# A transformer layer on eight cores: the second half rewritten, first x transposed on TensorE, part of the shared gate/up between the latent steps

### What is the reference?

```python
qkv = x @ qkv_w + qkv_b                      # x (1, 16384, 1024)
local = _local_attention(heads(q), heads(k), heads(v))
pooled = x.reshape(B, nlat, chunk, D).mean(axis=2)          # 64 latent tokens
rq = x @ rq_w + rq_b                         # 4 latent heads of 64
rk, rv = jnp.split(pooled @ rkv_w + rkv_b, 2, axis=-1)
lattn = jax.nn.softmax(jnp.where(lat_allowed, rq @ rk.T * lscale, NEG), axis=-1)
remote = (lattn @ rv) @ rout_w + rout_b
gate = jax.nn.sigmoid(local @ gl_w + remote_h @ gr_w)
mixed = gate * local + (1.0 - gate) * remote_h
x = _layernorm(x + mixed @ out_w + out_b)
# mixture of experts: C = 1024, 16 experts of 256, shared part of 2048
shared_out = jax.nn.silu(xf @ shared_gate_w.T) * (xf @ shared_up_w.T) @ shared_down_w.T
topk_idx, w, _ = _route(xf, router_w, correction_bias)      # 4 of 16 experts, 2 of 4 groups
routed = sum over the 4 experts: w * (silu(xf @ gate_w[e]) * (xf @ up_w[e])) @ down_w[e]
x = _layernorm(x + shared_out + routed)
```

### Which lines change?

The functions `phase1` and `ffn` are written anew, with other scratch tensors and another layout of the weights in the inputs; `phase0` changes at its start.

- `phase0`: the first 512 tokens and the halo are transposed by TensorE and copied by ScalarE; x is loaded in four parts and the first weights in two.
- `phase1`: the latent step handles two 128-token tiles with all four heads at once, through block-diagonal `rk_bd` and `rv_bd`; the mask is added by a matmul; the 16 gates of a chunk come from one accumulation. In step s of six run the latent part of chunk s, the output projection, layer norm, transposes and router logits of chunk s-1, and, in steps 2 to 4, eight groups of shared gate/up of chunk s-2, whose silu is made from tanh. GpSimd adds the output bias and casts the weights of experts 8 to 15 and the shared down weights to bf16 in memory.
- `ffn`: the other 40 groups run first; their hidden values go to memory. The routing also inverts the slot table, so that an expert tile gathers its token rows by an indirect DMA in place of the scatter. Gate, up and down weights of all experts lie in one resident tensor, read at a dynamic address through 12 views. All 16 tiles of shared down run at the end, each with its combination and the second norm.

```diff
@@ phase0, first x
+        def first_turns(lo, hi):
+            for b in range(lo, hi):
+                tt, h = divmod(b, 2)
+                if b < 8 and h == 0:
+                    e.wait_ge(s_x0[tt], 16)
+                if b >= 2:
+                    e.wait_ge(x0_ev, b - 1)
+                src = xown[:, tt, :] if b < 8 else xhalo
+                for j in range(4):
+                    f = 4 * h + j
+                    m = e.transpose(ps_bt[b % 2][:, j * 128:(j + 1) * 128], src[:, f * 128:(f + 1) * 128],
+                                    ident[:])
+                m.then_inc(x0_mm, 1)
@@ sync_p0
-        turn(0)
-        e.wait_ge(s_halo, 16)
-        e.dma_start_transpose(out=xfmh, in_=xhalo).then_inc(s_xfmh, 16)
@@ phase1, the order on TensorE
-        for c in range(4):
-            n = GEN_CHUNK * c
-            for qt in range(4):
...
+        for s in range(6):
+            A, B = s < 4, 1 <= s < 5
+            F = 2 <= s < 5
+            c, T0 = s, 4 * (s - 1)
+            if A:
+                lat_scores(c, 0)
+                lat_scores(c, 1)
+            if s >= 2:
+                turns(T0 - 1)
+            if B:
+                outs(T0)
+            if A:
+                lat_turns(c)
+                lat_values(c)
+            if B:
+                outs(T0 + 1)
+            if s >= 2:
+                logits(T0 - 1)
+            if F:
+                gate_up(s, 0)
+            if A:
+                remotes(c, 0, 4)
+            if B:
+                turns(T0)
+            if F:
+                gate_up(s, 1)
...
@@ phase1, gate/up between the steps
+        def gate_up(s, j):
+            n = NF * (s - 2) + j
...
+            x = slice(512 * (s - 2), 512 * (s - 1))
+            if n >= 1:
+                e.wait_ge(fgu_ok, n)
+            for cc in range(8):
+                m = e.matmul(ps_fg[:], k.gu[:, j, 0, cc, :], k.y1fm[:, cc, x], start=(cc == 0), stop=(cc == 7))
+            m.then_inc(fg_mm, 1)
+            if n >= 1:
+                e.wait_ge(fh_ok, n)
+            for cc in range(8):
+                m = e.matmul(ps_fu[:], k.gu[:, j, 1, cc, :], k.y1fm[:, cc, x], start=(cc == 0), stop=(cc == 7))
+            m.then_inc(fu_mm, 1)
+        def hidden(s, j):
...
+            e.scalar_tensor_tensor(out=fgu[:], in0=fth[:], scalar=1.0, in1=ps_fg[:], op0=OP.add,
+                                   op1=OP.mult).then_inc(fgu_ok, 1)
@@ ffn, x of an expert tile and its weights
-                e.indirect_dma_start(out=d["xs_sp"], in_=y1bf[:, T, :],
-                                     out_offset=bass.IndirectOffsetOnAxis(
-                                         ap=t["slotu"][:, kk, T:T + 1], axis=0),
-                                     in_offset=None).then_inc(s_scat, 16)
+        def gather(i):
+            if i >= 3:
+                e.wait_ge(xt_mm, i - 2)
+            e.indirect_dma_start(out=xr[i % 3][:], out_offset=None, in_=d["y1b_sp"],
+                                 in_offset=bass.IndirectOffsetOnAxis(ap=tok[:, i:i + 1], axis=0)
+                                 ).then_inc(s_xr[i % 3], 16)
+        def load_base(i):
+            reg = e.alloc_register(f"tile_expert{i}")
+            e.reg_load(reg, teo[0:1, i:i + 1])
+            base[i] = e.snap(reg, min_val=0, max_val=15 * 6144)
+            e.free_register(reg)
+        def expert_matmul(out, x, i, at, start, stop):
+            off = base[i]
+            m = e.matmul(out, x, wxs[at // 512][:, bass.DynSlice(off, 512)], start=start, stop=stop)
+            e.free_register(e.lower_val(off * 2 + (W0 + 2 * at)))
+            return m
@@ ffn, expert gate/up and down
-            for c in range(8):
-                o = off + 512 * c
-                m = e.matmul(ps[i % 2][:], xT[:, i % 2, c, :], flat[:, bass.DynSlice(o, 512)],
-                             start=(c == 0), stop=(c == 7))
-                if c > 0:
-                    e.free_register(e.lower_val(o))
-                e.free_register(e.lower_val(o * 2))
-                e.free_register(e.lower_val(o * 2 + W_OFF))
+            for c in range(8):
+                m = expert_matmul(ps[i % 2][:], xT[:, i % 2, c, :], i, 512 * c, c == 0, c == 7)
-                    m = e.matmul(ps[2 + nh][:], hT[:, i % 2, c, :],
-                                 dwb[:, i % 4, c * 1024 + nh * 512:c * 1024 + nh * 512 + 512],
-                                 start=(c == 0), stop=(c == 1))
+                    m = expert_matmul(ps[2 + nh][:], hT[:, i % 2, c, :], i, 4096 + c * 1024 + nh * 512,
+                                      c == 0, c == 1)
@@ ffn, the tail on TensorE
-        for b in range(2):
-            for j in range(16):
...
-                gate_up(32 + 16 * b + j, lambda c: y1fm[:, c, b * 512:(b + 1) * 512])
+        for T in range(16):
+            e.wait_ge(s_hsr[T % 4], 16 * (T // 4 + 1))
+            if T >= 2:
+                e.wait_ge(y2a, T - 1)
+            for nh in range(2):
+                for c in range(16):
+                    m = e.matmul(psd[T % 2][nh][:], hsr[:, T % 4, c, :], sdw[:, c, nh * 512:(nh + 1) * 512],
+                                 start=(c == 0), stop=(c == 15))
+            m.then_inc(sd_mm, 1)
```

More of the change, by code:

```diff
@@ L406, in evict @@
                 e.wait_ge(bias_ok, 1)
+            if c == 0 and j == 8:
+                e.wait_ge(bd_zero, 1)
             if j == 0 and c >= 2:
@@ L618, in phase1 @@
[L618 to L629, removed]
@@ new lines, in free_gen, with free_tr, lat_scores @@
+            if n >= 2:
+                a, v = GEN[n - 2]
+                if a:
+                    e.wait_ge(gen_act, a)
+                if v:
+                    e.wait_ge(gen_dve, v)
+        def free_tr(m):
+            if m >= 1:
+                e.wait_ge(tr_ev, m)
+        def lat_scores(c, p):
+            n = g_sc(c, p)
+            free_gen(n)
+            o = gen[n % 2]
+            mask = t["latmask"][:, 4 * c + 2 * p:4 * c + 2 * p + 2, :].unsqueeze(2).broadcast_to([128, 2, 4, 64])
+            e.matmul(o[:], t["ident"][:], mask, start=True, stop=False)
+            for q in range(2):
+                gq = 4 * c + 2 * p + q
+                for fh in range(2):
+                    m = e.matmul(o[:, 256 * q + 128 * fh:256 * q + 128 * fh + 128],
+                                 t["rq_sb"][:, fh, gq * 128:(gq + 1) * 128],
+                                 t["rk_bd"][:, fh].rearrange("p a b -> p (a b)"), start=False,
+                                 stop=(q == 1 and fh == 1))
+            m.then_inc(sc_mm, 1)
@@ new lines, in lat_values, with remotes @@
+        def lat_values(c):
+            e.wait_ge(tr_ev, tr_lat(c) + 1)
+            for fh in range(2):
+                n = g_pv(c, fh)
+                free_gen(n)
+                e.matmul(gen[n % 2][:], t["rv_bd"][:, fh].rearrange("p a b -> p (a b)"), lpT[:, fh, :],
+                         start=True, stop=True).then_inc(pv_mm, 1)
+        def remotes(c, lo, hi):
+            if lo == 0:
+                e.wait_ge(gen_act, GEN[g_pv(c, 1)][0])
+                if c == 0:
+                    e.wait_ge(k.s_routw, 16)
+            for of in range(lo, hi):
+                n = g_ro(c, of)
@@ L759, in tensor_p1, with gates @@
-            e.wait_ge(mix, 8 * (c + 1))
-            if c == 0:
+        def gates(c):
+            n = g_gz(c)
+            e.wait_ge(gen_act, GEN[g_ro(c, 7)][0])
+            e.wait_ge(s_lre[c % 2], 16 * (c // 2 + 1))
+            free_gen(n)
+            for f in range(8):
+                e.matmul(gen[n % 2][0:16, :], t["glgr"][:, f, :], localre[:, c % 2, f, :],
+                         start=(f == 0), stop=False)
+            for f in range(8):
+                m = e.matmul(gen[n % 2][0:16, :], t["glgr"][:, 8 + f, :], remote[:, f, :],
+                             start=False, stop=(f == 7))
+            m.then_inc(gz_mm, 1)
@@ L761, in tensor_p1, with reps, outs @@
+        def reps(c, lo, hi):
+            e.wait_ge(gen_act, GEN[g_gz(c)][0])
+            for f in range(lo, hi):
+                n = g_rep(c, f)
+                free_gen(n)
+                e.matmul(gen[n % 2][:], t["rep16"][:, f, :], tf_sb[:], start=True, stop=True
+                         ).then_inc(rep_mm, 1)
+        def outs(T):
+            b, mt = divmod(T, 4)
+            if mt == 0:
+                e.wait_ge(mix, 8 * (b + 1))
+            if T == 0:
                 e.wait_ge(k.s_outw, 16)
-            for mt in range(4):
-                if 4 * c + mt >= 1:
-                    e.wait_ge(y0, 4 * c + mt)
+            for nh in range(2):
+                if T >= 1:
+                    e.wait_ge(y0, 2 * T - 1 + nh)
@@ new lines, in logits @@
+        def logits(T):
+            e.wait_ge(tr_ev, tr_y1(T) + 1)
+            if T == 0:
+                e.wait_ge(k.s_routerw, 16)
+            for c in range(8):
+                m = e.matmul(k.ps_lg[:, T * 16:(T + 1) * 16], k.y1fm[:, c, T * 128:(T + 1) * 128],
+                             t["routerw"][:, c, :], start=(c == 0), stop=(c == 7))
```

(164 more changed lines are left out.)

1449 lines of the change are left out of this document (664 added, 785 removed).

### What does the profiler show before the change?

One profiled execution on the slowest core, in us unless ns is written; L12 is line 12 of the kernel. 1 busy time (PEld: TensorE's weight loads), 2 busy tenths in 40 slices (PEclk: granted clock), 3 DMA queues, 4 the chain that ended last, 5 costly groups with the idle time before them and its releaser, 6 DMA issues.

```text
span 1933.2 us, 25510 instructions; the slowest of 8 cores (1894.7 to 1933.2 us)
## 1 busy us (share of the span) xinstructions
PE 1227.3 (63%) x6631; PEld 528.3 (27%) x6631; DVE 771.4 (40%) x1836; ACT 571.8 (30%) x1409; POOL 306.2 (16%) x341
## 2 busy tenths in 40 slices
PE   0658999996034353625368714807999999647876
PEld 0323444443011111111234301303443444212332
DVE  3115767678133352525444400101322332126764
ACT  0205554646130212130352000002444444102432
POOL 1011111110500000000000472101222222113230
PEclk9978999999556575757599956958999999878988
DMA  9949686860799996011628759998999999977762
GB/s 158 144 74 158 108 147 107 130 110 2 207 270 252 174 140 137 33 55 45 244 98 183 264 213 143 215 164 238 311 312 298 299 311 308 296 262 239 250 204 91
DMA packets 180867, 357.31 MB, mean 185 GB/s; under 512 B 38848, under 2 KB 90624, under 8 KB 179072
## 3 DMA queue, kind: packets, MB, share of 16 engines
q0 software_dynamic: 95488, 178.43, 46.6%
q1 hardware_dynamic: 83808, 156.54, 24.3%
q10 hardware_dynamic: 1440, 20.71, 3.5%
HBM read 314.89 MB, written 131.33 MB: 231 GB/s over the span
## 4 chain that ended last, share of the span: by engine, by line
PE 23%; issue 10%; DVE 5%; POOL 4%; DMA 4%; DVEq 3%; SPq 2%; ACT 1%; another core or an unknown queue 1%; ACTq 0%; POOLq 0%
PE ps L1287 10%; PE ps L1315 4%; POOL xs_sp L1057 3%; PE ps L1231 2%; PE ps L1218 2%; PE tr L1267 2%; PE ps L1224 2%; SPq L1142 2%; DVEq L1682 1%; DVE hs L1478 1%; DVE rsum L1678 1%; DVE acc L1678 1%; POOL wexp L1064 1%; DMA wexp<-up_w 1%
## 5 line engine op out<-in xcount | busy, mean ns | idle before, releaser
L1287 PE MATMUL ps<-wexp,xT 128*128 x632 | 200.4, 380 | 57.4 <-DMA wexp<-up_w 52.9
L1224 PE MATMUL ps<-y1fm,suw 128*128 128x512 bf16 x512 | 129.0, 398 | 76.2 <-DVE hs L1478 58.2
L1218 PE MATMUL ps<-y1fm,sgw 128*128 128x512 bf16 x512 | 134.3, 410 | 59.9 <-issue 33.4
L432 ACT ACTIVATE p_b<-ps_sc,mn_sb 128x256 bf16<-128x256 f32 x256 | 119.0, 470 | 153.2 <-DVE mn_sb L516 153.2
L279 PE MATMUL ps_pr<-xfm,qkvw 128*128 128x512 bf16 x512 | 123.5, 390 | 62.7 <-DMA xfm<-xown 62.7
L1649 DVE TENSOR_TENSOR h<-sg,ps 128x256 bf16<-128x256 bf16 x79 | 33.2, 421 | 283.1 <-ACT sg L1422 283.1
L1231 PE MATMUL ps<-sdw,hs 128*128 128x512 bf16 x512 | 117.9, 395 | 34.2 <-DVE hs L1478 34.2
L1478 DVE TENSOR_TENSOR hs<-sgs,ps 128x512 bf16<-128x512 bf16 x64 | 43.5, 687 | 219.0 <-remote 83.3
L1084 POOL DMA_INDIRECT dwb<-dwbf_sp,dwi x79 | 74.1, 938 | 269.5 <-PE ps L1315 268.4
L516 DVE TENSOR_REDUCE mn_sb<-ps_sc 128x2 f32<-128x512 f32 x128 | 87.8, 686 | 72.3 <-PE ps_sc L326 70.6
L1375 ACT ACTIVATE sgs<-ps 128x512 bf16<-128x512 f32 x64 | 37.3, 596 | 258.6 <-remote 114.2
(11 more groups left out here) (204 smaller groups left out, 1940.6 us busy)
## 6 DMA issues: line engine op xcount, KB each, us to landing
ys_sp<-yb SPq DMA_DIRECT2D x79, 512.0 KB
ring<-x_all POOLq DMA_DIRECT2D x64, 512.0 KB, 6.7
xr<-xs_sp SPq DMA_DIRECT2D x79, 256.0 KB
xs_sp<-zero ACTq DMA_DIRECT2D x9, 2048.0 KB, 50.7
xres<-x_own SPq DMA_DIRECT2D x16, 512.0 KB, 34.2
dwbf_sp<-down_w POOLq DMA_DIRECT2D x16, 512.0 KB, 195.6
y_sp<-y0b SPq DMA_DIRECT2D x16, 512.0 KB, 6.7
y0t<-y_sp SPq DMA_DIRECT2D x16, 512.0 KB, 12.1
```

The source lines that it names most:

```text
L432: a = e.activation(out=p_b[:, G % 2, hh * 256:(hh + 1) * 256], in_=ps_sc[G % 2][:, hh * 256:(hh + 1) * 256], func=AF.Exp, bias=mn_sb[:, G ...
L1218: m = e.matmul(ps[n % 2][:], sgw[:, c, j * 128:(j + 1) * 128], x(c), start=(c == 0), stop=(c == 7))
L1224: m = e.matmul(ps[2 + n % 2][:], suw[:, c, j * 128:(j + 1) * 128], x(c), start=(c == 0), stop=(c == 7))
L1287: m = e.matmul(ps[i % 2][:], xT[:, i % 2, c, :], flat[:, bass.DynSlice(o, 512)], start=(c == 0), stop=(c == 7))
```

### What were the times without the change?

| What | Value |
| --- | --- |
| time, median of 3 runs | 1935.42 us (1933.34 to 1941.13) |
| profiled execution: time / span of the slowest core | 1934.77 us / 1933.2 us |
| busy: TensorE / VectorE / ScalarE / GpSimd | 1227.3 / 771.4 / 571.8 / 306.2 us |
| TensorE's wait for the first x (`ps_pr<-xfm,qkvw`, released by `DMA xfm<-xown`) | 62.7 us |
| TensorE busy in 100 to 350 us, clock | 209.95 of 250 us, 0.92 |
| TensorE busy in 680 to 760 us, clock | 35.32 of 80 us, 0.65 |
| TensorE busy in 1060 to 1160 us, clock | 44.85 of 100 us, 0.74 |
| TensorE busy in 1250 to 1550 us, clock, DMA | 221.68 of 300 us, 0.89, 269 GB/s |
| TensorE busy in 1750 to 1850 us, clock | 75.37 of 100 us, 0.90 |
| DMA from 1317 us to the end | 162.76 MB, 264 GB/s |

### What was predicted before the run?

The prediction saw a row of stages, each with its own limit, no single engine bounding the second half. Terms: 520 + 290 + 145 + 10 + 328 + 225 = 1518 us; forecast 1520 us, between 1430 and 1620 us.

### What happened to the run time?

Run time went down by 22.2%.

The kernel now takes 1507.24 us (median of 9 runs, 1501.28 to 1523.88) where the kernel before took 1934.38 us beside it: a ratio of 0.7781, 95% interval 0.7763 to 0.7800. The profiled execution took 1508.02 us.

What follows compares the result with a forecast made beforehand.

Steps and rivals of the forecast that it cites:

- the wait up to 1316.7 us: Between norm and expert tiles: first eight experts load under the 40 groups (145 us), so this wait goes; 10 us left.
- First x: Start of the kernel: TensorE's first x needs one small load and half the first weights; the front loses perhaps 25 us.
- the first half: Everything before the latent part: should end near 520 us.
- 45 to 75 us for a full step, about 290 us in all: Latent block with output projection, norm and 24 groups interleaved: VectorE and TensorE become the limits.
- The expert tiles: Expert stage: 4.15 us a tile, 328 us for 79 tiles, against 4.1 us a tile before.
- the removed gather and the simpler addresses: Expert tiles: the 512 KB weight gather goes, dynamic down matmuls need less address arithmetic each; 4.15 us a tile taken.
- The tail: Last 16 tiles after losing 32 gate/up groups: 3.5 MB each at 264 GB/s, 13 us a tile, 225 us with last store.
- The way to the slower side: Token gathers of some 26 us make a tile 8.6 us, crowded queues stretch latent steps: 1950 us; chance of slower 0.03.

### Why was the prediction right, and where its terms were not?

**The main cause.** The measured outcome, 427 us less, comes first of all from the expert weights: this stage gives 205 us. Before, GpSimd loaded them only behind the scatter of the token rows, and the first expert tile waited for all 16 experts, so 358 us lay between the norm and the first expert matmul (on core 0 TensorE did nothing for the last 119.52 us of them). After, it is 153 us, filled by 40 groups of shared gate/up at the full clock, and the first tile waits for six experts only. Two runs show it: with the loads of eight experts issued only after the groups, the new kernel took 1614.84 us in place of 1508.02 us (94 us more when the kernel before, which ran beside it, is taken as the measure), and its TensorE stood still for 115 us; without the scatter the old kernel was 62 us faster and this stage 68 us shorter. What waiting for fewer experts gives by itself was not run. The prediction said that the wait up to 1316.7 us would go and put 155 us for this stage. This step was right.

The second part of the gain, in the latent block, is not shown by a run that isolates it. With all 24 groups moved out the new block took 312 us where the old one took 447 us; the larger steps, their overlap with the output projection and the norm, and y0 that is no longer stored and reloaded changed together.

**First x.** The prediction gave 25 us to the front. With the DMA transposes put back alone the new kernel was 21 us slower (11 to 31 us), and the front itself is 21 us shorter than before, so the size was right. The base was not: the prediction let the first half end near 520 us, from 545 us, but on the slowest core before the latent part began at 497.8 us. It ends at 473.6 us after (median), 46 us before the forecast.

**The latent block.** "45 to 75 us for a full step, about 290 us in all" is the term that failed most: 355 us (367 us on the slowest core). Steps 1, 2 and 3 took 77, 86 and 99 us. The 24 groups alone are not the reason: with all of them moved out the block still took 312 us, and the step that has none takes 77 us. The prediction let a step last as long as its busiest engine; in that step TensorE is busy 39 and VectorE 35 of 77 us, at a clock of 0.70, and they wait for each other: over the whole block TensorE waits 63.9 us for VectorE's normalized rows alone, before it can transpose them. Part of it is a wait for the residual x. In step 1, after the timeline of GpSimd and VectorE:

```profile
566.76 2.34 POOL L725 TENSOR_TENSOR xres<-xres,outbrep 128x1024 f32<-128x1024 f32 x1 [59.65 <-DMA xres<-x_own]
...
569.34 1.29 DVE L1131 TENSOR_TENSOR y0b<-ps_out,xres 128x512 f32<-128x512 f32 x2 [19.74 <-POOL xres L725]
```

VectorE stood still for 19.74 us because x of that tile had been requested at 551.18 us and was there only at 566.76 us, while the queues were busy to 0.94. GpSimd's queue, which carries the casting of expert weights to memory in this block, took 69.0% of the queues' time in that step; whether x would come sooner without it was not tried. The rest of the 65 us I take for the latency of the steps; that is read from the trace and not tested. The prediction saw the interleaving as work at engine limits; it saves 43 us against the same groups behind the block, since half of their 83 us of matmuls fall into idle time.

**The expert tiles.** The prediction took 4.15 us for a tile, 328 us; the stage took 321 us. That was right for the wrong reason. The address in one register step frees the matmuls: with the old three steps alone put back, the stage grew to 432 us. Undisturbed, a tile takes 3.4 us. (The prediction's reading that the tiles before ended near 1647 us was early: the last down matmul starts at 1656.1 us.) The gain is given back at both ends, as the counts of stores in two stretches of 85 us, 1150 to 1235 and 1235 to 1320 us, show (count, size, median us to landing):

```profile
ys_sp<-yb SPq DMA_DIRECT2D x25, 512.0 KB, 3.5
```

```profile
ys_sp<-yb SPq DMA_DIRECT2D x18, 512.0 KB, 7.2
sdw<-sdb_sp SPq DMA_DIRECT2D x4, 1024.0 KB, 20.2
```

In the second stretch the loads for the tail share the queue with the stores, which land in 7.2 us instead of 3.5 us, and 18 tiles pass instead of 25. In the first 150 us the weights of the last five experts still arrive, and 36 tiles (79 - 25 - 18) take 4.2 us each. No run took these collisions away. The prediction held the removed gather and the simpler addresses for one small gain; the old kernel with fixed addresses alone gained 8 us, because its queues at 322 GB/s then held the tile. The change is faster per tile because it takes away both limits.

**The tail.** The prediction had 225 us, 13 us a tile at 264 GB/s; it took 186 us. By the trace transfers do set it, as said, but at a higher rate (from 1320 us to the end):

```profile
DMA packets 15130, 55.17 MB, mean 297 GB/s; under 512 B 1680, under 2 KB 1680, under 8 KB 15120
```

The 264 GB/s were a mean over a stage in which the queues had idle time; 55.17 MB in 186 us are 297 GB/s. No run isolated the tail. More than half of its 92 us less is work that moved: 32 groups left it, some 111 us of matmuls at 0.216 us each, and 8 tiles of shared down came in, 55 us (both estimates).

**The way to the slower side.** The prediction's rival was a token gather of 26 us. No row of before shows such a gather (on core 0 those of the down weights landed in 7.8 us, median), and after the change the token gathers of 1150 to 1235 us landed in 4.7 us.

In sum, for the median core: 46 us too much in the front, 65 us too little in the latent block, 2 and 7 us too much in the groups and the experts, 39 us too much in the tail. The errors cancel to 30 us (the terms sum to 1518 us, the median core ended at 1488 us), and the time of 1507 us against 1520 us is nearer than the terms deserve.

### What carries over to other kernels?

Ask of a long wait for a load what holds its destination, and how much of the load the first user needs: here the token rows held four experts' room and the shared gate/up weights eight, and the first tile waited for all 16. Another way to order the tokens and another layout let 12.6 MB of weights land under matmuls. Work that keeps TensorE busy, put between the steps of a latency chain, cost here about half of what it costs behind it, 43 of 83 us. Where two limits stand at the same height, as the address arithmetic and the transfers of an expert tile did, an experiment that removes one of them can show next to nothing, 8 us here; find the second before dropping the idea. And take the start of each stage from its first instruction, not from a slice of the page.

### What did the runs show of the hardware?

Register arithmetic for a dynamic matmul address can bound TensorE: with three steps for each address, 12 such matmuls made a tile of 5.5 us, with one step 3.4 us, with the same transfers. Eight of them started over 2.42 us and 1.72 us.

Two stretches in which loads that cast f32 to bf16 were the largest part moved 149 and 163 GB/s, by the bytes written, with the queues busy to 0.94 and 0.92; a stretch without casts moved 322 GB/s at 0.99. Each byte written by such a cast stands for two read, so the GB/s of a stretch with casting loads say less than its share of the queues.

While the kernel before wrote its scatter, ScalarE and VectorE stood still on cores 4 to 7, one die, and not on cores 0 to 3, for operations whose inputs, on core 5, had been there for some 25 us. Core 5 before: start, length, what, idle before and its releaser.

```profile
1140.59 0.60 ACT L1375 ACTIVATE sgs<-ps 128x512 bf16<-128x512 f32 x1 [42.22 <-remote]
...
1167.98 0.69 DVE L1478 TENSOR_TENSOR hs<-sgs,ps 128x512 bf16<-128x512 bf16 x1 [52.74 <-remote]
```

TensorE's last four half groups stretched from 1098.5 to 1172 us by it. The product of VectorE that ScalarE's operation waited for had ended at 1115.25 us, and ScalarE started at 1140.59 us. The stage from the groups to the first expert matmul took 366.1 to 370.9 us on cores 4 to 7 and 345.1 to 350.1 us on cores 0 to 3. In the old kernel with fixed addresses it was the other die: ScalarE waited 85.8 to 93.6 us for "remote" on cores 0 to 3 and not on 4 to 7, and the stage took 362.7 to 371.9 us there and 348.1 to 352.8 us on the others. Without the scatter no core had it (5.4 us at most), and the stage took 288.7 to 291.7 us on all eight. So the stop is not the cause of the long stage, since the cores without it waited for the weights all the same, but it goes with some 20 us on the cores that have it, the slowest one among them. What held the two engines stays open; it was not tried.
